# Gated layer: ScalarE writes the high part of the activations, and its row of scalings and copies is ordered anew

## What was changed

ScalarE now writes `XH` itself, from `xt` with the scale and without the rounding constant, two pieces ahead of the two rounding pieces of each batch. VectorE's eight writes of `XH` are gone; it keeps the two `XL` pieces of the first batch. GpSimd's `XL` pieces wait for the rounding pass. ScalarE's row was: eight roundings, gate pairs 0 and 1, the second weight's three copies, the Sigmoid table, the other pairs. It is now: batches 0 and 1 (four instructions each), pairs 0 and 1, batch 2, pairs 2 and 3, batch 3, the weight's copies, the table, the other pairs.

```diff
@@ -975,7 +975,7 @@
                 b = ORDER[1][p]
                 for c in range(KC):
                     ap = Q["xt"][:, c, b * S:(b + 1) * S]
-                    gp.wait_ge(nx_ready, KC * p + c + 1)
+                    gp.wait_ge(q_magic, KC * p + c + 1)
                     gp.tensor_scalar(ap, ap, -MAGIC, 1.0, ALU.add, ALU.mult).then_inc(x_whole, 1)
                     gp.wait_ge(x_whole, KC * (p - 1) + c + 1)
                     gp.tensor_tensor(XL[:, c, b * S:(b + 1) * S], ap, XH[:, c, b * S:(b + 1) * S].bitcast(F32),
@@ -1285,8 +1285,13 @@
 
             act.wait_ge(scales, 1)
             act.wait_ge(nxt_ready, KC * B)
-            for p in range(B):
+
+            def scale_x(p):
+
                 b = ORDER[1][p]
+                for c in range(KC):
+                    act.activation(XH[:, c, b * S:(b + 1) * S], Q["xt"][:, c, b * S:(b + 1) * S], ACT.Copy,
+                                   scale=sc[:, F_X:F_X + 1]).then_inc(x_high, 1)
                 for c in range(KC):
                     ap = Q["xt"][:, c, b * S:(b + 1) * S]
                     act.activation(ap, ap, ACT.Identity, scale=sc[:, F_X:F_X + 1],
@@ -1298,11 +1303,16 @@
                     act.wait_ge(ug_done, made_by)
                     act.activation(to, source, ACT.Copy).then_inc(ug_copied, 1)
 
+            scale_x(0)
+            scale_x(1)
             copy_gates(range(2))
+            scale_x(2)
+            copy_gates(range(2, 4))
+            scale_x(3)
             for a in range(3):
                 copy_weight(1, a, 4 + a)
             act.activation(table[:, :], magic[:, 0:1], ACT.Sigmoid)
-            copy_gates(range(2, W2_AT // 2))
+            copy_gates(range(4, W2_AT // 2))
             for a in range(3):
                 copy_weight(2, a, 4 + a)
             copy_gates(range(W2_AT // 2, GATE_PARTS))
@@ -1827,16 +1837,12 @@
             spread_max(0, 7)
             link(dve, dve.tensor_scalar(sc[:, S_X:S_X + 1], sc[:, A_MAX:A_MAX + 1], 1.0 / QMAX, TINY, ALU.mult, ALU.max))
             dve.reciprocal(sc[:, F_X:F_X + 1], sc[:, S_X:S_X + 1]).then_inc(scales, 1)
-            for p in range(B):
-                b = ORDER[1][p]
-                for c in range(KC):
-                    dve.wait_ge(q_magic, KC * p + c + 1)
-                    ap, high = Q["xt"][:, c, b * S:(b + 1) * S], XH[:, c, b * S:(b + 1) * S]
-                    dve.tensor_scalar(high, ap, MAGIC, None, ALU.subtract).then_inc(nx_ready, 1)
-                    if p == 0:
-                        dve.wait_ge(nx_ready, c + 1)
-                        dve.scalar_tensor_tensor(XL[:, c, b * S:(b + 1) * S], ap, MAGIC, high.bitcast(F32),
-                                                 ALU.subtract, ALU.subtract).then_inc(x_low, 1)
+            b = ORDER[1][0]
+            for c in range(KC):
+                dve.wait_ge(q_magic, c + 1)
+                dve.scalar_tensor_tensor(XL[:, c, b * S:(b + 1) * S], Q["xt"][:, c, b * S:(b + 1) * S], MAGIC,
+                                         XH[:, c, b * S:(b + 1) * S].bitcast(F32),
+                                         ALU.subtract, ALU.subtract).then_inc(x_low, 1)
 
             weight_scales(2)
 
@@ -2471,7 +2477,7 @@
                     pe.wait_ge(qw_split, w + 1)
                 for kc in range(KC):
                     if k < BANKS and c == 0:
-                        pe.wait_ge(nx_ready, KC * p + kc + 1)
+                        pe.wait_ge(x_high, KC * p + kc + 1)
                     for r in range(2):
                         pe.matmul(bank(k % 4), WG[:, r, w, kc, c * P:(c + 1) * P], XH[:, kc, b * S:(b + 1) * S],
                                   start=(kc == 0 and r == 0), stop=False)
```

More of the change, by code:

```diff
@@ L266, in build_program @@
         max_spread = sem("max_spread")
-        nx_ready = sem("nx_ready")
+        x_high = sem("x_high")
         nx_turned = sem("nx_turned")
```

## The program it belongs to

```python
def act_qdq(x):
    qmax = 2.0 ** (ACT_BITS - 1) - 1.0
    scale = jnp.maximum(jnp.max(jnp.abs(x)) / qmax, 1e-12)
    return jnp.clip(jnp.round(x / scale), -qmax - 1.0, qmax) * scale
...
x = act_qdq(x)
up = act_qdq(x @ lpbq_dequant(w_up).T)
gate = act_qdq(x @ lpbq_dequant(w_gate).T)
sig = fixed_qdq_u16(jax.nn.sigmoid(gate))
gate = act_qdq(gate * sig)
o = act_qdq(gate * up)
return o @ lpbq_dequant(w_down).T
```

## Baseline

| what | value |
|---|---|
| time, median of 3 | 895.25 us |
| the profiled execution: its time, its span | 895.4 us, 893.8 us |
| mean granted TensorE clock over the span | 0.973 |
| scale of the activations ready, first scaling on ScalarE | 732.54 us |
| 740 to 760 us (gate product): busy PE, DVE, ACT, POOL | 20.0, 19.9, 10.7, 19.3 us of 20 |
| granted clock, 730 to 780 us | 1.00 |
| GpSimd's quantisation of the third weight (lines 954, 960, 963) | 2.79 + 4.61 + 2.79 us |
| last gate copy on the chain of waits (line 1299) | starts 766.14 us |
| first scaled gate piece (line 1326) | starts 773.33 us |

### One profiled run, no edit

How to read it: one execution, slowest core, us unless ns; L and a number is a source line. 1 busy time by engine, 2 the same in 40 slices (tenths; PEclk the granted TensorE clock), 3 DMA queues, 4 the chain that set the end, 5 groups by cost and what they waited for, 6 DMA issues and landing times.

```text
span 893.8 us, 14607 instructions
## 1 busy us (share of the span) xinstructions
PE 829.9 (93%) x4638; PEld 491.2 (55%) x4639; DVE 622.5 (70%) x1187; ACT 502.0 (56%) x667; POOL 183.5 (21%) x299
## 2 busy tenths in 40 slices
PE   9999999999998999999997999999999959992498
PEld 6543333333458899999964433333334648771487
DVE  5898888888772222224267988888886589798942
ACT  4566777777741122222154677777777575697650
POOL 3241111111165000000071522000005419100000
PEclk9999999999999999999998999999999989996699
DMA  8898456664363111111469673334320000000011
GB/s 292 184 280 243 95 165 164 178 177 124 109 224 108 36 35 35 35 35 36 151 199 251 196 191 74 68 80 84 84 43 2 1 1 1 0 1 0 1 42 53
DMA packets 66559, 91.14 MB, mean 102 GB/s; under 512 B 24134, under 2 KB 50630, under 8 KB 66502
## 3 DMA queue, kind: packets, MB, share of 16 engines
q1 hardware_dynamic: 59196, 67.83, 29.4%
q0 software_dynamic: 5584, 19.93, 6.6%
q10 hardware_dynamic: 1728, 2.75, 0.8%
HBM read 62.64 MB, written 27.44 MB: 101 GB/s over the span
## 4 chain that ended last, share of the span: by engine, by line
PE 74%; DVE 8%; ACT 6%; DMA 4%; issue 3%; POOL 2%; SPq 2%; DVEq 0%; ACTq 0%; POOLq 0%
PE PS L2249 13%; PE PS L2217 13%; PE PS L2238 12%; PE PS L2408 9%; PE PS L2393 8%; PE PS L2504 5%; PE PS L2349 3%; PE PS L2476 2%; POOL BIG L790 2%; PE PS L2263 2%; PE PS L2180 1%; PE PS L2484 1%; DMA qk_parts<-BIG 1%; ACT BIG L1326 1%; ACT BIG L1313 1%
## 5 line engine op out<-in xcount | busy, mean ns | idle before, releaser
L1618 DVE TENSOR_REDUCE MX<-PS 128x1 f32<-128x512 f32 x512 | 321.0, 682 | 44.1 <-PE PS L2217 43.4
L1195 ACT ACTIVATE Pt<-PS 128x1024 f32<-128x1024 f32 x256 | 248.1, 1021 | 99.6 <-PE PS L2238 99.6
L2217 PE MATMUL PS<-KSt,BIG 96*128 96x512 bf16 x512 | 175.4, 384 | 5.3 <-DVE bias_row L1505 3.9
L2238 PE MATMUL PS<-BIG,KSt 99*128 99x512 bf16 x512 | 150.1, 379 | 2.1 <-ACT Pt L1195 1.4
L2249 PE MATMUL PS<-Pt,VS 128*17 128x512 f32 x1024 | 136.2, 598 | 0.0
L2217 PEld LDWEIGHTS PS<-KSt,BIG 96*128 96x128 bf16 x512 | 40.6, 97 | 144.9 <-DVE MX L1618 87.5
L1742 DVE COPY KSt<-PS 128x256 f32<-128x256 f32 x23 | 9.8, 424 | 110.8 <-PE PS L2380 110.8
L2393 PEld LDWEIGHTS PS<-KSt,Pt 128*128 128x128 f32 x736 | 85.6, 192 | 2.0 <-issue 0.9
L2393 PE MATMUL PS<-KSt,Pt 128*128 128x128 f32 x736 | 86.0, 275 | 0.7 <-issue 0.7
L2238 PEld LDWEIGHTS PS<-BIG,KSt 99*128 99x128 bf16 x512 | 49.3, 98 | 56.0 <-ACT Pt L1195 4.9
L847 POOL TENSOR_TENSOR MP<-MX,zrow 128x16 bf16<-128x16 f32 x32 | 7.0, 217 | 275.9 <-DVE MX L1618 275.9
(11 more groups left out here) (207 smaller groups left out, 1161.0 us busy)
## 6 DMA issues: line engine op xcount, KB each, us to landing
qk_parts<-BIG SPq DMA_DIRECT2D x64, 192.0 KB, 3.4
BIG<-in_w POOLq DMA_DIRECT2D x12, 1024.0 KB, 6.0
BIG<-qk_parts SPq DMA_DIRECT2D x32, 192.0 KB, 3.4
KSt<-qk_parts SPq DMA_DIRECT2D x32, 192.0 KB, 3.8
v_rows<-BIG SPq DMA_DIRECT2D x8, 544.0 KB, 4.3
VS<-v_rows SPq DMA_DIRECT2D x32, 136.0 KB, 3.0
BIG<-qk_parts SPq DMA_DIRECT2D x32, 128.0 KB, 3.9
KSt<-qk_parts SPq DMA_DIRECT2D x32, 128.0 KB, 3.9
```

The source lines that it names most:

```text
L1195: act.activation(PP[:, 2 * (kc % 2) + half, :, :].rearrange("p h t -> p (h t)"), ST[half], ACT.Exp, scale=DK ** -0.5).then_inc(exp_done, 1)
L1618: dve.tensor_reduce(MX[:, g % 2, i % TB, i // TB:i // TB + 1], ring(i), AX.X, ALU.max, negate=True).then_inc(max_taken, 1)
L2217: pe.matmul(ring(i), QS[0:ROWS, g, h, qc * P:(qc + 1) * P], KS[0:ROWS, g, h, :], start=True, stop=True).then_inc(max_done, 1)
L2238: last = pe.matmul(ST[half][:, i * S:(i + 1) * S], KS[0:ROWS + PARTS, g, h, kc * P:(kc + 1) * P], QS[0:ROWS + PARTS, g, h, :], start=True, ...
```

## Measured

Change in run time: +0.63%.

| | before | after |
|---|---|---|
| median of 15 runs | 895.67 us | 901.21 us |
| ratio, 95% interval | | 1.0063 [1.0047, 1.0078] |
| profiled execution: time, span | 895.4, 893.8 us | 898.0, 896.4 us |
| first scaling on ScalarE | 732.54 us | 730.78 us |
| GpSimd starts on the third weight, counted from the first scaling | 15.81 us | 20.51 us |

The change made the kernel 0.63% slower, 5.6 us with an interval of 4.2 to 7.0. In the two profiled executions the loss lies in one place: between the first scaling and the first gate conversion, where "after" needs 4.34 us more. Behind it nothing differs. Ahead of it, where no instruction changed, the profiled execution of "after" happened to be 1.76 us quicker, which is why the spans differ by only 2.6 us (4.34 - 1.76).

A forecast was written before the change was run, and what follows sets the result against it. TensorE was taken to bound the gate product; of two overlapping delays the larger, about 5.0 us from the late third weight, was added to 895.25 us, giving 900.2 us, range 898.2 to 902.2.

The forecast's parts named there:

- TensorE bounds the stretch and VectorE only trails: Gate product: groups follow at 1.36 us on TensorE, chain of waits runs through it; VectorE, nearly full, only trails.
- The first group comes 0.64 us later, as its `XL` waits for ScalarE's fourth instruction: Start of gate product: block 1's `XL` ready at 736.24 instead of 735.60, so groups come 0.64 us later.
- TensorE stands 2.5 us before group 12: Gate product: pair 4, behind weight copies and table, copied at 754.25; group 12 wants it at 751.75, a 2.5 us wait.
- GpSimd starts on the third weight some 5 us late, and the two waits overlap: Before group 18: GpSimd begins near 753.5, not 748.35; TensorE, 3.1 us late, finds the weight 5 us late; larger delay counts.
- One for one to the kernel's end, 5.0 us: From the third weight onward: the larger delay, about 5.0 us, passes undiminished to the gate's end and the kernel's.
- a dip of the clock after the waits: After TensorE's stalls: a dip of the granted clock would add one or two microseconds.
- The rival, stalls shortened by VectorE's lighter load, with 895.9 us: Gate product: GpSimd and ScalarE finish sooner, only the first step's delay remains, end about 895.9 us; within 0.3% given 0.08.

## Looking back

### Why the prediction was right, and where its sizes were off

The main cause: ScalarE's new row brings batch 3 late to GpSimd, GpSimd therefore starts late on the third weight, and TensorE has to wait for that weight in the middle of the gate product. In the traces GpSimd began it 20.5 us after the first scaling instead of 15.8, TensorE turned it at 30.9 instead of 26.6, and the 4.3 us went on undiminished to the first gate conversion (45.1 instead of 40.8 us) and to the end. With GpSimd quantising that weight before batch 3's split, and with pair 4 copied ahead of the second weight and the table, the kernel took 896.3 us, 0.13% above before, though ScalarE still did all the added writes. Both edits are needed: behind the late third weight lies TensorE's wait of 2.19 us before group 12, for pair 4, which ScalarE's longer row also brings late.

- *TensorE bounds the stretch and VectorE only trails.* Right. VectorE had eight instructions fewer and idled more (waits of 1.2, 3.8 and 3.2 us between gate maxima); the end did not come sooner.
- *The first group comes 0.64 us later, as its `XL` waits for ScalarE's fourth instruction.* Right in kind, too large: 0.41 us. The term that was mis-sized is the scaling without the rounding constant. It was charged 0.72 us, the spacing of the roundings, and took 0.62 (two started 1.24 us ahead of the next form). The Trainium skill, "ScalarE: Activation LUTs", section "What ACT_TABLE_LOAD costs", charges about 93 ns for every pointer operand of an ACTIVATE; by that rule the copy, which has its scale but not its bias from memory, should be that much shorter, and the trace agrees with 0.62 against 0.71 us.
- *TensorE stands 2.5 us before group 12.* Right: 2.19 us. Batch 3's four instructions took 2.64 us and not 2.88, by the same cheaper writes, which is most of the difference.
- *GpSimd starts on the third weight some 5 us late, and the two waits overlap.* Right: 4.7 us late in starting, 4.3 us at the turning. The sum had a slip: GpSimd was to start 5.15 us late, and the 0.4 us by which the weight used to be ready early come off that, so its own terms give 4.7 and not 5.0. The same 0.4 us lie between the measured 4.7 and 4.3. That the delays overlap was shown by taking them away one by one, each time against executions of the kernel before. The full change had the ratio 1.0063. With pair 4 copied ahead of the second weight and the table it was 1.0069, nothing gained, and the wait before the turning grew from 1.28 to 3.80 us; had the waits added up, 2.2 us would have been gained and the ratio been near 1.004, below the interval (1.0055 to 1.0083). With GpSimd quantising the third weight before batch 3's split it was 1.0045, some 1.6 us gained; the intervals overlap, and the firmer sign is the turning at 29.5 us instead of 30.9. With both it was 1.0013, some 4.5 us gained.
- *One for one to the kernel's end, 5.0 us.* The traces have 4.34 us in the stage and nothing behind it. The 15 runs have 5.5 us between the medians and 4.2 to 7.0 by the ratio's interval, so 4.3 lies just inside its lower end. If the rest of about a microsecond is real, its source is not shown, and that the forecast of 900.2 us came so close to the measured 901.2 is in part luck. The prediction left one or two microseconds for a dip of the clock after the waits. In the profiled execution of the change there was none: the granted clock stayed at 1.00 through both waits, and it stood at 0.50 from 728 to 734 us, where it delayed nothing in the stage (the first group ended 0.56 us after its `XL`, as before). In another execution, with pair 4 copied earlier, it fell to 0.57 over 736 to 740 us, while the first groups ran, and pair 1 was copied 1.6 us later. So the clock is a candidate, and no more.
- *The rival, stalls shortened by VectorE's lighter load, with 895.9 us.* It fell: TensorE's two waits measured 2.19 and 1.28 us, where the prediction's own times give 2.5 and 1.9.

Two things were outside the prediction. With ScalarE writing the high part but scaling all batches first, the kernel took 901.5 us, because group 4 then starts only when pair 0 is copied, 11.6 us after the first scaling (before 7.6). With the new order but VectorE still writing, it took 901.3 us, because VectorE's gate maxima queue behind the late writes: the first gate conversion came 47.4 us after the first scaling (before 40.8), where I had expected 43.5. So each half of the change alone costs about what the whole costs, and in each case TensorE waits for something else.

### What to carry to other kernels

Before an in-order engine is given more work, lay out its whole row with start times and ask of each output who else waits for it: here the loss ran through a third engine, which had been on time by only about half a microsecond. Where an engine waits twice, and what ends the second wait does not depend on the first, the larger delay hides the smaller, and mending the smaller alone shows nothing; take both away before the theory is given up. When work leaves an engine that trails, look whether the chain of waits passes through it; here it did not, and nothing was gained.

### What the runs showed of the hardware

- In a wait of TensorE of 3.80 us in the middle of the product the granted clock fell from 1.00 (2.4 GHz) to 0.50 (1.2 GHz): the twelve transposes behind it took 2.82 us and not 1.53. Behind one of 4.57 us (the run with the new order alone) it was 0.62 over the next 4 us. Waits of 2.19, 1.92, 1.79 and 1.28 us in the same stage left it at 1.00. So a wait can cost more than its length. Length alone did not decide: ahead of the stage a wait of 3.57 us was followed by 1.00 in the kernel before, and one of 3.69 us by 0.50 in the kernel after.
- ScalarE's table load took 1.28 us, and no idle time shows around it: the copy ahead ended at 749.48, the load began at 749.49 and the next instruction at 750.79.
- Single executions of one kernel differed by about 6 us (897.9 to 903.9 in 15 runs), and the unchanged part ahead of the stage by 1.8 us between two profiles, as large as the effects looked for. Counting from an event at the start of the stage took the second of these out: three of the five expected stretches (45.0, 41.3 and 43.8 us) were met within about 0.1. The other two missed by what happened inside the stage, the maxima behind the late writes (47.4 for 43.5) and the lower clock (49.3 for 45.1).
